# Layer one's experts: the combination in the experts' block, one-hots built during the last expert, the first expert's pieces in another order

### What does this kernel compute?

```python
logits = jnp.einsum('btc,ce->bte', x, router_w) + router_b
cap = int(LOAD_FACTOR * K * Tt // E)                  # 33
probs, pos, idx, einp = jax.vmap(lambda xb, lb: _get_expert_inputs(xb, lb, cap))(x, logits)
...
h = jnp.einsum('eti,eih->eth', einp2, w_c_fc) + b_c_fc
g = jnp.einsum('eti,eih->eth', einp2, w_gate) + b_gate
o = jnp.einsum('eth,eho->eto', jax.nn.silu(h * g), w_c_proj) + b_c_proj
...
def collect(eo, i, p, pr):
    sel = eo[i, p]
    return jnp.sum(pr[..., None] * sel, axis=1)
return jax.vmap(collect)(o, idx, pos, probs)
```

### Which lines change?

- `ex` is laid out by sequence, then expert, then slot, so that the transposes of the combination read a sequence's outputs where they lie; the copies to `own_ex` are gone. The roundings, subtractions and output copies of an expert now go over runs of 33 elements.
- The combination moves from a block of its own into the experts' block. Its tiles lie in the even expert's weights, which are free by then; 8 one-hots fit there. VectorE builds those of sequences 0 to 7 after each of the last expert's 8 pieces, and those of 8 to 15 between the additions to `X`.
- In the first expert: GpSimd splits piece 7 ahead of the last sequence's one-hot, the ranks of that sequence are taken one half step earlier, and in the second half the weight roundings stand between the gate's copy and the Silus and no longer behind them.
- In the last round of the attention before it, two weight roundings stand ahead of a copy of slots.

```diff
...
     def take_slots(self, bank, q, c):
-        return self.nc.scalar.copy(self.sh.ex[:, c, :, bass.ds(q * CAP, CAP)], bank[:, 0:E1 * CAP].rearrange("p (e s) -> p e s", e=E1))
+        return self.nc.scalar.copy(self.sh.ex[:, c, q, :, :], bank[:, 0:E1 * CAP].rearrange("p (e s) -> p e s", e=E1))
...
                 evacuate("key2", i, par)
-                evacuate("slots1", i, par)
                 if i == B - 1:
                     act.wait_ge(e1.w_in[0], 48)
                     round_piece(0)
                     round_piece(1)
+                evacuate("slots1", i, par)
                 exps(i, 1, 0)
...
+        CH = [(0, 3), (3, 6), (6, 8)]
+        Y_BANK = 3
+        SLOTS = 8
+        flat = lambda t: t[:, :, :].rearrange("p c n -> p (c n)")
+        free_gate, free_fc, free_proj = flat(w.even.gate), flat(w.even.fc), flat(w.even.proj)
+        gT = free_gate[:3 * CAP, 0:6 * T].rearrange("p (u q t) -> p u q t", u=2, q=3)
+        oS = free_fc[:3 * CAP, 0:6 * D].rearrange("p (u q n) -> p u q n", u=2, q=3)
+        fit = free_proj.shape[1] // (E1 * CAP)
+        oneh = [(free_proj[:T, b * E1 * CAP:(b + 1) * E1 * CAP] if b < fit else
+                 free_gate[:T, 6 * T + (b - fit) * E1 * CAP:6 * T + (b - fit + 1) * E1 * CAP]).rearrange("p (e s) -> p e s", e=E1)
+                for b in range(SLOTS)]
+        sel, part = fb("sel", [T, 2, CAP]), fb("part", [T, 2, E1, CAP])
+        ohc_ready, tr_mm, tr_ready, y_mm, x_ready, comb_chain, stored = (
+            sem("ohc_ready"), sem("tr_mm"), sem("tr_ready"), sem("y_mm"), sem("x_ready"), sem("comb_chain"), sem("stored"))
...
@@ -2691,6 +2687,10 @@
...
+                for b in range(B):
+                    sp.wait_ge(x_ready, b + 1)
+                    sp.dma_start(sh.out[b], sh.X[:, b, :]).then_inc(stored, 16)
+                sp.wait_ge(stored, 16 * B)
...
                 split_piece(0, 6)
+                split_piece(0, 7)
                 dispatch.one_hot(pool, LAST, (slots_mm, 2))
-                split_piece(0, 7)
...
-                    nc.scalar.copy(ex_high[:, 0, :, halves[half]], ex[:, :, 0, halves[half]]).then_inc(ex_rounded, 1)
+                    nc.scalar.copy(ex_high[:, 0, :, halves[half]].rearrange("p c (b s) -> p c b s", s=CAP), ex[:, :, half * B // 2:(half + 1) * B // 2, 0, :]).then_inc(ex_rounded, 1)
...
+                    if half == 1 and j >= 3:
+                        act.wait_ge(piece_used, s - 2)
+                        round_piece(0, j + AHEAD - 1)
                     act.wait_ge(u_ready, s + 2)
                     nc.scalar.activation(hid[:, u, half, :], ubuf[:, u, half, :], ACT.Silu)
                     if s >= 2:
                         act.wait_ge(piece_used, s - 1)
                     nc.scalar.activation(hid_high[:, u, :], ubuf[:, u, half, :], ACT.Silu).then_inc(hid_done, 1)
-                    if half == 1 and j >= 2:
+                    if s == 2 * NJ - 1:
                         round_piece(0, j + AHEAD)
...
+                def combine(b):
+                    u = b % 2
+                    act.wait_ge(tr_mm, b + 1)
+                    if b >= 2:
+                        act.wait_ge(y_mm, b - 1)
+                    k = 4 * u
+                    nc.scalar.copy(gT[:, u, 0:2, :], ps[:3 * CAP, k, 0:2 * T].rearrange("p (q t) -> p q t", q=2))
+                    nc.scalar.copy(gT[:2 * CAP, u, 2, :], ps[:2 * CAP, k, 2 * T:3 * T])
+                    nc.scalar.copy(oS[:, u, 0:2, :], ps[:3 * CAP, k + 1, :].rearrange("p (q n) -> p q n", q=2))
+                    nc.scalar.copy(oS[:2 * CAP, u, 2, :], ps[:2 * CAP, k + 2, 0:D]).then_inc(tr_ready, 1)
+
                 opening(act, half_step)
                 pairs(act, pair)
+                act.wait_ge(piece_split, (E1 - 1) * NJ)
+                for b in range(B):
+                    combine(b)
...
                 def round_inputs(e, u):
-                    nc.vector.tensor_copy(ex_high[:, u, :, :], ex[:, :, e, :]).then_inc(ex_rounded, 1)
...
-                    nc.vector.tensor_tensor(ex_low[:, u, :, :], ex[:, :, e, :], ex_high[:, u, :, :].bitcast(F32),
+                    nc.vector.tensor_tensor(ex_low[:, u, :, :].rearrange("p c (b s) -> p c b s", s=CAP), ex[:, :, :, e, :], ex_high[:, u, :, :].bitcast(F32).rearrange("p c (b s) -> p c b s", s=CAP),
...
-                        last = nc.vector.tensor_scalar(ex[:, mo, e, :].rearrange("p (a n) -> p a n", a=2),
-                                                       ps[:, 4 + 2 * mo:6 + 2 * mo, 0:HALF],
+                        last = nc.vector.tensor_scalar(ex[:, mo, :, e, :].rearrange("p (a b) s -> p a b s", a=2),
+                                                       ps[:, 4 + 2 * mo:6 + 2 * mo, 0:HALF].rearrange("p a (b s) -> p a b s", s=CAP),
...
+                        if is_last and u == 1:
+                            one_hot(j)
+
+                def one_hot(b):
+                    link = chained(dve, comb_chain, b * 2)
+                    if b < SLOTS:
+                        dve.wait_ge(piece_split, (E1 - 1) * NJ)
+                    else:
+                        dve.wait_ge(tr_mm, b - SLOTS + 1)
+                    for n in range(2):
+                        last = nc.vector.tensor_scalar(sel[:, n, :], sh.c("slots")[:T, :], held[:, b, n:n + 1],
+                                                       prob[:, n, b:b + 1], ALU.is_equal, ALU.mult)
+                    link(last)
+                    for n in range(2):
+                        last = nc.vector.tensor_tensor(part[:, n, :, :], bc(sh.hot[:, b, n, :], CAP), mid(sel[:, n, :], E1), ALU.mult)
+                    link(last)
+                    nc.vector.tensor_tensor(oneh[b % SLOTS], part[:, 0, :, :], part[:, 1, :, :], ALU.add).then_inc(ohc_ready, 1)
+
+                def rows(b):
+                    dve.wait_ge(y_mm, b + 1)
+                    nc.vector.tensor_tensor(sh.X[:, b, :], sh.X[:, b, :], ps[:T, Y_BANK + 4 * (b % 2), 0:D], ALU.add).then_inc(x_ready, 1)
...
-                    if s == 5:
+                    if s == 4:
                         take_ranks(LAST, 1)
...
+                for b in range(B):
+                    rows(b)
+                    if b + SLOTS < B:
+                        one_hot(b + SLOTS)
...
-                opening(pe, half_step)
-                out_half(2 * NJ - 2)
-                pairs(pe, pair)
-                out_products(E1 - 1, NJ - 1, E1 * NJ - 1)
-
-        ffn.close()
-
-
-        CH = [(0, 3), (3, 6), (6, 8)]
-        Y_BANK = 3
-        sel = sb("sel", [T, 2, CAP])
-        part = sb("part", [T, 2, E1, CAP])
-        oneh = sb("oneh", [T, 2, E1, CAP])
-        own_ex = sb("own_ex", [128, 2, 2, E1, CAP])
-        gT = sb("gT", [3 * CAP, 2, 3, T])
-        oS = sb("oS", [3 * CAP, 2, 3, D])
-        ohc_ready, ownx_ready, tr_mm, tr_ready, y_mm, x_ready, comb_chain = (
-            sem("ohc_ready"), sem("ownx_ready"), sem("tr_mm"), sem("tr_ready"), sem("y_mm"), sem("x_ready"), sem("comb_chain"))
-        stored = sem("stored")
-        with nc.Block() as block:
...
-                def matrix(b, u, later):
-                    link = chained(dve, comb_chain, b * 2)
-                    one_hot(dve, link, b)
-                    if later:
-                        dve.wait_ge(tr_mm, b - 1)
-                    nc.vector.tensor_tensor(oneh[:, u, :, :], part[:, 0, :, :], part[:, 1, :, :], ALU.add).then_inc(ohc_ready, 1)
-
-                def rows(b, u):
-                    dve.wait_ge(y_mm, b + 1)
-                    nc.vector.tensor_tensor(sh.X[:, b, :], sh.X[:, b, :], ps[:T, Y_BANK + 4 * u, 0:D], ALU.add).then_inc(x_ready, 1)
-
-                matrix(0, 0, False)
-                matrix(1, 1, False)
-                with dve.Fori(0, B - 3, 2) as b:
-                    for u in range(2):
-                        matrix(b + 2 + u, u, True)
-                        rows(b + u, u)
-                for u in range(2):
-                    rows(B - 2 + u, u)
-
-            @block.gpsimd
-            def _(pool):
-                def step(b, u, later):
-                    if later:
-                        pool.wait_ge(tr_mm, b - 1)
-                        pool.sem_inc(passed, 1)
-                    for c in range(2):
-                        last = nc.gpsimd.tensor_copy(own_ex[:, u, c, :, :], ex[:, c, :, bass.ds(b * CAP, CAP)])
-                    last.then_inc(ownx_ready, 1)
-
-                sequences(pool, step)
...
+                def transposes(b):
+                    u = b % 2
                     k = 4 * u
-                    nc.scalar.copy(gT[:, u, 0:2, :], ps[:3 * CAP, k, 0:2 * T].rearrange("p (q t) -> p q t", q=2))
-                    nc.scalar.copy(gT[:2 * CAP, u, 2, :], ps[:2 * CAP, k, 2 * T:3 * T])
-                    nc.scalar.copy(oS[:, u, 0:2, :], ps[:3 * CAP, k + 1, :].rearrange("p (q n) -> p q n", q=2))
-                    nc.scalar.copy(oS[:2 * CAP, u, 2, :], ps[:2 * CAP, k + 2, 0:D]).then_inc(tr_ready, 1)
-
-                sequences(act, step)
-
```

(105 more changed lines are left out.)

### What did one profiled run look like?

How to read it: one execution, slowest core, us unless ns; L and a number is a source line. 1 busy time by engine, 2 the same in 40 slices (tenths; PEclk the granted TensorE clock), 3 DMA queues, 4 the chain that set the end, 5 groups by cost and what they waited for, 6 DMA issues and landing times. The chain is left out here.

```text
span 1845.9 us, 36898 instructions
## 1 busy us (share of the span) xinstructions
PE 1648.0 (89%) x12703; PEld 1361.0 (74%) x12703; DVE 1114.3 (60%) x2665; ACT 888.3 (48%) x2544; POOL 576.5 (31%) x896
## 2 busy tenths in 40 slices
PE   5997599999998786799999759999999879999988
PEld 3665467777776475688888647777777679999986
DVE  4776467777776443477776535666666434444446
ACT  2333256555555142255555534444444346666644
POOL 2112222433443243322221021323222256444413
PEclk8998699999998898799999879999999989999999
DMA  8000323443350353100000030000000032123001
GB/s 250 0 0 1 117 76 118 128 126 126 126 168 11 131 176 107 28 11 14 14 11 1 1 110 17 18 16 12 18 18 1 1 136 70 69 82 124 1 1 40
DMA packets 87274, 114.25 MB, mean 62 GB/s; under 512 B 4788, under 2 KB 76680, under 8 KB 86888
## 3 DMA queue, kind: packets, MB, share of 16 engines
q1 hardware_dynamic: 82008, 99.56, 16.9%
q0 software_dynamic: 5136, 12.98, 2.1%
HBM read 64.68 MB, written 47.84 MB: 61 GB/s over the span
## 5 line engine op out<-in xcount | busy, mean ns | idle before, releaser
L1027 ACT ACTIVATE c_probs<-ps,c_negmax 112x375 f32<-112x375 f32 x256 | 143.7, 581 | 2.1 <-DVE c_negmax L1126 2.1
L1224 PEld LDWEIGHTS ps<-const,c_probs 112*125 112x125 f32 x768 | 97.8, 193 | 48.1 <-DVE c_pT L1142 27.5
L1126 DVE TENSOR_REDUCE c_negmax<-ps 112x2 f32<-112x750 f32 x128 | 114.2, 934 | 25.6 <-PE ps L1255 25.6
L1224 PE MATMUL ps<-const,c_probs 112*125 112x112 f32 x768 | 115.9, 288 | 3.6 <-ACT c_probs L1027 2.4
L1924 PE MATMUL ps<-xnT,s_qkv 128*128 128x224 f32 x512 | 112.3, 369 | 4.6 <-ACT e_gate_up L1717 4.1
L1733 ACT ACTIVATE s_probs<-ps,s_negmax 112x112 f32<-112x112 f32 x256 | 86.7, 365 | 37.1 <-DVE s_negmax L1791 37.1
L1924 PEld LDWEIGHTS ps<-xnT,s_qkv 128*128 128x128 f32 x512 | 96.1, 196 | 10.7 <-ACT e_gate_up L1717 5.7
L1312 PE MATMUL ps<-parts 128*125 128x256 f32 (+1 forms) x480 | 91.0, 327 | 5.5 <-DVE X L1077 2.4
L2846 DVE TENSOR_TENSOR e_hid_low<-xnT,e_hid_high 128x528 fp32r<-128x528 f32 x56 | 41.5, 742 | 84.6 <-ACT e_hid_high L2763 84.6
L1015 ACT COPY c_pT<-ps 125x672 f32<-125x672 f32 x64 | 46.1, 720 | 84.7 <-PE ps L1224 84.7
L2536 PE MATMUL ps<-const,c_probs 112*125 112x112 f32 x384 | 66.1, 282 | 18.3 <-DVE c_pT L2360 13.0
(11 more groups left out here) (468 smaller groups left out, 5109.9 us busy)
## 6 DMA issues: line engine op xcount, KB each, us to landing
expert_rows<-d_zero SPq DMA_DIRECT2D x16, 2240.0 KB, 11.5
c_ctx_in<-in_ctx SPq DMA_DIRECT2D x32, 375.0 KB
e_x_in<-expert_rows SPq DMA_DIRECT2D x43, 128.0 KB, 2.1
expert_rows<-e_y POOLq DMA_DIRECT2D x43, 128.0 KB, 2.1
e_w_gate_even<-in_L_ffn_w_gate SPq DMA_DIRECT2D x4, 1024.0 KB, 5.0
e_w_fc_even<-in_L_ffn_w_c_fc SPq DMA_DIRECT2D x4, 1024.0 KB, 7.4
e_w_proj_even<-in_L_ffn_w_c_proj SPq DMA_DIRECT2D x4, 1024.0 KB, 10.4
c_kv<-in_L_ffn_w_gate SPq DMA_DIRECT2D x4, 1024.0 KB, 5.1
```

What stands on the lines that cost most here:

```text
L1027: last = nc.scalar.activation(probs[:, g % 2, r, :], ps[:T, r, 0:S], ACT.Exp, bias=negmax[:, par, h:h + 1], accum_out=sums[:, par, h:h + 1])
L1126: nc.vector.tensor_reduce(negmax[:, par, h:h + 3:2], ps[:T, 2 * piece:2 * piece + 2, 0:S], AX.X, ALU.max, negate=True).then_inc(max_done, 1)
L1224: last = nc.tensor.transpose(ps[:KC, BANK_PT + r % 2, k * T:(k + 1) * T], probs[:, g % 2, r, k * KC:(k + 1) * KC], ident[:T, :T])
```

### How long did it take before?

| | before |
|---|---|
| median of 3 runs | 1842.51 us (1840.54 to 1845.58) |
| profiled execution, its own time | 1847.91 us |
| span of the profiled execution | 1845.9 us |
| PE busy | 1648.0 us (89%) |
| DVE busy | 1114.3 us (60%) |
| ACT busy | 888.3 us (48%) |
| POOL busy | 576.5 us (31%) |

### What happened to the run time?

Run time went down by 0.83%.

The changed kernel takes 1827.01 us (median of 8 runs, 1821.55 to 1833.21), the kernel before 1842.78 us beside it (8 runs, 1837.0 to 1846.41). The ratio is 0.9917 with a 95% interval of 0.9895 to 0.9939.

The account below looks back on a forecast made before the run. TensorE was taken to bound both places where the change acts, except where another engine makes it wait; -3.7 - 1.5 + 5.5 - 4 - 4 = -7.7 us gave 1835 us, range 1829 to 1841.

Parts of the forecast that it names:

- the combination: After the last expert: -4 us at its start and -4 us in its loop over the sequences.
- the new combination with its one-hots: Last expert and combination together: +5.5 us for one-hots built in the last expert, -4 and -4 us in the combination.
- the wait for piece 7: First expert, first half: TensorE's 3.73 us wait for GpSimd's low half of piece 7 goes whole, -3.7 us.
- the roundings between the Silus: First expert, second half: weight roundings fill ScalarE's wait for VectorE, cutting TensorE's 1.99 us wait, -1.5 us.
- a last expert that cost less than forecast: Last expert: one-hots on VectorE between the pieces delay TensorE's path, +5.5 us in all.
- the last expert's loop: VectorE per piece: 1.35 us free, one-hot 1.98 us; piece 0 adds 2.0 us, the six following about 0.6 each.
- the two terms of the first expert: First expert: -3.7 us for the wait for piece 7 and -1.5 us for the roundings ahead of the Silus.
- The start: Combination's start: TensorE's 4.4 us wait for the first one-hot shrinks to the output copies; block change and row copies go, -4 us.
- the loop: Combination's loop: other waits of 3.0 us and more in weight loads shrink; both engines need about 2.3 us a sequence, -4 us.
- the absence of GpSimd: Combination's loop: no GpSimd beside VectorE, with one-hots eight ahead, was counted in the loop's -4 us.
- The forecast's way to no gain: Last expert: one-hots between pieces take 3 us instead of 2, costing 8 us more, time 1843 us.

### Why was the prediction wrong in its size, though right in its direction?

**The main cause.** The change made the kernel 15.3 us faster, and most of it comes from the orders of work ahead of the second expert, not from the combination. With those orders alone put back the kernel took 1840.97 us, ratio 0.9986 (0.9971 to 1.0001) to the kernel before, and this interval does not touch that of the changed kernel (0.9895 to 0.9939). So the orders carry 12.7 us and the new combination with its one-hots 2.6 us, where the forecast had 5.2 and 2.5. By the stages of the two traces it is 10.4 and 4.8 us; the 4.8 us lie within the interval of the timed 2.6 us (5.3 us faster to no difference). Of the 10.4 us, 7.8 are waits of TensorE that are gone (idle for 18.6 us before and 10.8 changed), and 2.7 are shorter busy time of the same matmuls (273.6 and 270.9 us).

**The sum, term by term.** By the stages the gain is 7.52 us more than the forecast's 7.7: 3.38 from a moved copy that had no term, 1.60 from the wait for piece 7, 0.26 from the roundings between the Silus and 2.68 from a last expert that cost less than forecast, less 0.40 in the combination. Three steps failed: the moved copy was left out, the two terms of the first expert were too small, and the last expert's loop was built from durations that do not hold there.

**The step that was left out.** The diff moves a copy of slots behind the rounding of two weight pieces in the last attention sequence; the forecast gave it nothing. In the kernel before, ScalarE waited 4.77 us for TensorE ahead of that copy, and its six rounding instructions (1.8 us) stood behind it, ahead of the exponentials. TensorE waited 2.86 us for the probabilities, and matmuls after the wait took 0.94 us for three. With the roundings ahead they fill ScalarE's wait, TensorE's wait is 1.03 us and the three take 0.55 us. The stage up to the first expert took 23.78 us before and 20.40 changed; with this order alone put back into the changed kernel it took 24.16 us. That stage is shown. The whole time of that last kernel, ratio 0.9917 (0.9901 to 0.9934), does not show the loss. With the new order alone in the kernel before, the wait fell to 1.03 us too, but the stage only to 21.68 us, and the three stages up to the last expert took 292.51 us against 292.15. So its share of the end result is open.

**The two terms of the first expert were too small.** By the stages they gave 7.1 us and not 5.2: TensorE's idle time fell by 6.1 us, its busy time by 0.9. In the first half of the first expert TensorE waits for GpSimd's low part of piece 7. The forecast counted the wait's 3.73 us; the half shrank by 5.30 us. The wait is shown to be the cause: put back in the changed kernel, it was 3.75 us long and the half took 28.59 us, against 23.28. The other 1.6 us lie in TensorE's busy time, 22.72 us before and 21.18 changed for the same matmuls. In the kernel before the granted clock was 1.00 from 1499 us to the start of the wait (about 1509), and behind it 0.50 at 1512.8 to 1513.6 us and 0.54 on to 1516; in the changed kernel it was 1.00 from 1489 us to the end of the half. The first matmul after the 3.75 us wait took 0.59 us, and 0.39 us after a wait of 1.82 us, in a kernel where GpSimd's order alone was the old one and the last ranks came early. The Trainium skill, in "TensorE: Matmul & The Clock Gate", section "What's actually happening", says that the array runs at half rate by default and that activity releases it. Of this the trace shows the two rates, 0.94 us at a granted clock of 0.50 and 0.55 us at 1.00 for three equal matmuls; what releases the clock no run here isolates. Part of such a loss can come back: with the wait put back alone, the stage behind the half began at a clock of 1.00 and took 1.5 us less (236.56 against 238.03), so that over all stages 3.7 us were lost, the length of the wait.

For the roundings behind the Silus the forecast had 1.5 us. ScalarE's half step is 2.66 us with them behind and 2.19 with them between. Put back alone they cost 3.2 us in their stage (2.6 of it idle time of TensorE) and a ratio of 0.9942. Between the kernel before and the changed one TensorE's idle time in that stage fell by 2.4 us, but its matmuls took 0.6 us longer, at a granted clock of 0.92 in place of 1.00 in the first 21 us, so that 1.8 us were left.

**Whether the three orders together are worth more than one by one is open.** Put back one at a time they cost 3.8, 3.7 and 3.2 us in the sum of stages, 10.7 us, and together 14.0 us. With all of them the granted clock was 0.66 in the stage ahead of the first expert and 0.90 at the start of the second half, lower than with any single one (0.72 and 0.92). But that is one execution: the kernel before has the same three orders, its clocks there were 0.71 and 1.00, and it took 10.4 us more in these stages than the changed kernel, about the sum of the three. The timed ratios give 0, 1.5 and 4.6 us one by one and 12.7 together, each uncertain by some 5 us (estimated from the two intervals of each). No run holds the clock fixed to settle it.

**The last expert was forecast at +5.5 us and cost 2.8.** The picture was right, that VectorE has 1.35 us free a piece and a one-hot takes more, but the loop of some 5.0 us was added up from durations taken where other work ran. A one-hot takes 1.70 us from its start to that of the next instruction, not 1.98: about 0.1 us is that the next instruction starts before the recorded end, and 0.2 us that the one-hot itself is shorter than the one read from the old combination. The low part starts 2.11 us after the input product, not 2.33, as ScalarE's second Silu now starts 0.55 us after its first and not 0.74. The loop is then 4.44 us and TensorE's own piece 4.38, so six pieces cost 0.4 us in all and not 3.6. The loss lies in piece 0, where the output copies (1.43 us) and a one-hot of 3.1 us follow each other; the one-hot is that long because GpSimd splits the last weights beside it (its two products take 1.77 us there and 0.78 alone). With each one-hot a piece later the stage took 31.48 us in place of 33.88. The Trainium skill says in "SBUF — State Buffer", section "SBUF: two separate sides", that a VectorE instruction with two inputs in SBUF and a GpSimd instruction that reads SBUF contend for one shared pair of ports, an exclusive lock on which the later one fully blocks. The 1.77 against 0.78 us agree, as these products have two such inputs.

**The combination was forecast at -8 us and gave 7.6.** The start gained 2.9 us and the loop 4.7, forecast 4 and 4. The loop is now bound by TensorE, busy for 32.94 of its 33.01 us, and takes 2.20 us a sequence in the mean of its 15 intervals, 2.52 before. Two things suffice each for most of it: with the copies on GpSimd gone and one-hots two ahead the loop took 34.91 us (37.75 before), and with eight ahead and the copies running beside it, for which nobody waited, 33.02 us. That the absence of GpSimd pays for itself in the new loop was wrong: it slows VectorE (0.99 to 1.19 us for two products in place of 0.78), and the stock of one-hots hides it.

The forecast's way to no gain, a one-hot of 3 us between the pieces through its waits on its own semaphores, happened in piece 0 alone and for another reason, the splits on GpSimd.

### What carries over to other kernels?

Go through every line of a diff, however small, and look up the stage in the trace: a moved line that lets an engine work inside a wait can shorten its stage nearly as much as the part that the change is named for (3.4 us against 4.8 here). Price a wait of TensorE at its length, look in the stages behind it for what the lower clock takes or gives back (up to 1.6 us either way here), and check such a gain on the whole time too, since the stage and the whole time need not agree. In a loop over several engines take start-to-start times from a stretch where the same engines are at work, not sums of durations from elsewhere, and check what runs on GpSimd beside a VectorE instruction before its duration is carried over.

### What did the runs show of the hardware that was not expected?

- Equal code took different times by where the lower clock fell. The stage behind the second half's start took 236.51 to 236.56 us in three executions whose clock was 1.00 at its start, and 238.03 to 238.10 us in four where it was 0.92. Timed runs of the changed kernel spread over 11.7 us, at mean granted clocks between 0.949 (1833.21 us) and 0.957 (1821.55 us).
- A comparison of 112 x 16 elements on VectorE took 3.47 us beside GpSimd's splits in one execution (five of them, one behind the other) and 0.56 us in another of the same code.
- Reading and writing the expert inputs in runs of 33 elements cost VectorE nothing: the rounding of 1056 columns took 0.70 us in both layouts, the subtraction 1.25 us, and the output copies 1.44 us before and 1.43 changed.
